# Decoder layers on one core: own-token term added at evacuation, last block in five stages

### Which function is being tuned?

```python
# layer 0, attention (16 heads of 16): S is a 16x16 state per head
kv = k[..., :, None] * v[..., None, :]
o  = einsum('bhk,bhkv->bhv', r, S + u[None, :, :, None] * kv)   # u: the own-token term
S  = d[..., None] * S + kv
# ... group norm, gate, FFN, cross attention, quantised FFN (hidden, then w_down) -> x3 = x2 + down
# layer 1, recurrent block on y1 = layernorm(x3)
delta = softplus(y1 @ W_delta + b_delta)
a     = mean over features of delta * A ;  h = exp(a) * h + mean(delta) * (B y1)   # 16 states
x4    = x3 + (h @ C + D * y1)
# layer 1, cross attention, one head of 256
q  = layernorm(x4) @ W + b
x5 = x4 + softmax(q @ ctx.T) @ ctx
# layer 1, quantised dense layer with per-token scales
out = x5 + int8_dense(layernorm(x5)) + bias
```

### Which lines change?

- `pass_a`: the product that put `cvT` into `o_bank` is gone, with its weight `by_value`; the first `pick` product of each half now opens the bank. The copy `ocT <- o_bank` moves from ScalarE to VectorE and becomes an addition with `cvT`, placed behind `head_rec(e, 7)`. The values' feature order becomes (k, h, j), and `v_scratch` is stored by two DMAs in place of one.
- Last block: five stages (e holds softmax's transpose, the product with the context and x5), a single ring of eight banks shared by all uses, a new order of work on every engine.
- There, the rounding of hidden values (`hr`) and the queries' bias (`qT`) move from VectorE to ScalarE; GpSimd's `dy = D*y1` and `res = x3 + dy` go: `D*y1` becomes products with a diagonal on TensorE, in the bank of `h @ C`, and x3 is kept by a DMA copy. x4 is copied by DMA for stage e, which also loads its own copy of the context.
- The second product for `dd` (with `a_mean`) goes; its factor is a per-state scale of ScalarE's exponential.

```diff
@@ pass_a @@
-            def outputs_out(a):                      # on ScalarE
-                act.wait_ge(*rS_used.at(a))
...
-                act.activation(ocT[:], o_bank[:], ACT.Copy).then_inc(o_free.sem, 1)
+            def outputs_out(a):                      # on VectorE
+                dve.wait_ge(*Dn.emptied("c", a))
+                dve.wait_ge(*rS_used.at(a))
...
+                dve.tensor_tensor(ocT[:], o_bank[:].rearrange("p (c t) -> p c t", c=C), cvT[:], ALU.add
+                                  ).then_inc(o_free.sem, 1)
...
                 if e is not None:
                     head_rec(e, 7)
+                if a is not None:
+                    outputs_out(a)
                 if s is not None:
                     own_token(s)
...
-                    if c == 0:
-                        pe.wait_ge(*Dn.emptied("c", b))
-                        if later(b):
-                            pe.wait_ge(*o_free.at(b - 1))
-                    pe.matmul(o_bank[:, cols_c], lhsT=by_value[:], rhs=cvT[:, c, :], start=True, stop=False)
+                    if c == 0 and later(b):
+                        pe.wait_ge(*o_free.at(b - 1))
                 pe.wait_ge(*rS_done.at(b, u + 1))
                 for k in range(NG):
                     ins = pe.matmul(o_bank[k * P // NG:(k + 1) * P // NG, cols_c], lhsT=pick[:, j, :],
-                                    rhs=rS[u % 2][:, k, :], start=False, stop=j == NJ - 1)
+                                    rhs=rS[u % 2][:, k, :], start=j == 0, stop=j == NJ - 1)
@@ last block: banks, DMAs @@
-            R0 = m2.ring("R0", 1, ["down", "y1T"])
-            R1 = m2.ring("R1", 2, ["z", "bx", "dd", "yo"])
-            R2 = m2.ring("R2", 3, ["cxT", "y2T", "q", "s", "pT", "pv"])
-            R3 = m2.ring("R3", 2, ["yqT", "out"])
+            R = Shared([m2.bank(f"R{n}") for n in range(8)], ...,
+                       [("z", B_), ("pT", E_), ("cxT", C_), ("pv", E_), ("bx", B_), ("yqT", D_), ("out", D_),
+                        ("y2T", C_), ("down", A_), ("q", C_), ("dd", B_), ("s", C_), ("yo", B_), ("y1T", A_)], B, 4)
...
+                        sp.dma_start(cxe[:], rows_of(ctx_d, e)).then_inc(cxe_in.sem, 16)
...
+                        sp.dma_start(res[:], x3[:]).then_inc(x3_kept.sem, 16)
...
+                        sp.dma_start(x4e[:], x4[:]).then_inc(x4e_in.sem, 16)
@@ last block: GpSimd @@
-                        pool.tensor_tensor(dy[:], y1[:], dvec[:].unsqueeze(1).to_broadcast([P, TT, D]), ALU.mult
...
-                        pool.tensor_tensor(res[:], x3[:], dy[:], ALU.add).then_inc(r_done.sem, 1)
@@ last block: ScalarE @@
+                    act.activation(hr[:], src, ACT.Copy, scale=inv[:, 1:2], bias=ROUND).then_inc(hr_done.sem, 1)
...
+                        ins = act.activation(qT[:, f, :], R.tile("q")[:, f * T:(f + 1) * T], ACT.Identity,
+                                             bias=cols[:, C + f:C + f + 1])
...
-                    act.activation(dA[:], R1.tile("dd")[0:NS, 0:T], ACT.Exp)
+                    act.activation(dA[:], R.tile("dd")[0:NS, 0:T], ACT.Exp, scale=a_col[:])
@@ last block: VectorE, order of a round (helpers named, bodies as before but for the moved operations) @@
+                    if d is not None: quantise(d)
+                    if c is not None: second_norm(c)
+                    if a is not None: quantise_hidden(a)
+                    if e is not None: attended(e)        # x5 = pv/sum + x4e, its statistics
+                    if d is not None: last_out(d)
+                    if a is not None: down(a)
+                    if b is not None: scan(b)
+                    if a is not None: first_norm(a)
+                    if c is not None: score_max(c)
+                    if b is not None: recurrent(b)       # x4 = yo + res, its statistics
@@ last block: TensorE, order of a round: z(b), pT(e), cxT(c), pv(e), bx(b), yqT(d), out(d), y2T(c), down(a),
   q(c), dd(b), s(c), yo(b), y1T(a) @@
-                            ins = pe.matmul(R1.tile("yo")[:, t * D:(t + 1) * D], lhsT=hs[:, t * P:(t + 1) * P],
-                                            rhs=cT[:], start=True, stop=True)
+                            for kc in range(C):
+                                part = R.tile("yo")[:, t * D + kc * P:t * D + (kc + 1) * P]
+                                pe.matmul(part, lhsT=hs[:, t * P:(t + 1) * P], rhs=cT[:, kc * P:(kc + 1) * P],
+                                          start=True, stop=False)
+                                ins = pe.matmul(part, lhsT=y1T[:, kc, t * P:(t + 1) * P], rhs=ddiag[:, kc, :],
+                                                start=False, stop=True)
```

More of the change, by code:

```diff
@@ L383, in store_v @@
                 sp.wait_ge(*Dn.emptied("v", b))
-                sp.dma_start(rows_of(v_d, b), vT[:]).then_inc(v_out.sem, 16)
+                for c in range(C):
+                    dst = one(v_d, b).rearrange("o (c q k) t -> c (o k) q t", c=C, k=NG)[c]
+                    sp.dma_start(dst, vT[:, c, :]).then_inc(v_out.sem, 16)
             def spread_v(b, u):
@@ L987, in set_up @@
                 for c in range(C):
-                    dve.tensor_copy(wv[:, c, :].rearrange("p (g j k) -> p g j k", j=NJ, k=NG),
-                                    wv_raw[:, c, :].rearrange("p (g k j) -> p g j k", j=NJ, k=NG)).then_inc(folded, 1)
+                    for n in range(C):
+                        dve.tensor_copy(wv[:, c, n * P:(n + 1) * P].rearrange("p (k h j) -> p k h j", k=NG, j=NJ),
+                                        wv_raw[:, c, n * P:(n + 1) * P].rearrange("p (h k j) -> p k h j", k=NG, j=NJ)
+                                        ).then_inc(folded, 1)
             def fold_gate():
@@ L1517, in pass_bc @@
         wqT = sb("wqT", [P, C, D], BF16)
-        a_mean, one_mean = sb("a_mean", [P, NS]), sb("one_mean", [P, NS])
-        cols = sb("cols", [P, 2 * C])
-        dvec, wscale, bias, dsrow = (sb(n, [P, D]) for n in ("dvec", "wscale", "bias", "dsrow"))
+        ddiag = sb("ddiag", [P, C, P])
+        a_col, one_mean = sb("a_col", [NS, 1]), sb("one_mean", [P, NS])
+        cols = sb("cols", [P, 3 * C])
+        wscale, bias, dsrow = (sb(n, [P, D]) for n in ("wscale", "bias", "dsrow"))
         ident, identb = sb("ident", [P, P]), sb("identb", [P, P], BF16)
@@ L1651, in _ @@
                     link(dve.tensor_scalar(s[:], s[:], scale[:, 0:1], None, ALU.mult))
+                dve.wait_ge(*W.emptied("vec", 0))
+                for f in range(C):
+                    dve.tensor_scalar(ddiag[:, f, :], ident[:], cols[:, 2 * C + f:2 * C + f + 1], None, ALU.mult)
             @block.tensor
@@ L1880, in pass_bc, with stages, body @@
             block = ctx2.enter_context(nc.Block())
+            def stages(k):
+                return [k - lag if 0 <= k - lag < B else None for lag in range(5)]
             def rounds(eng, body, steps=None):
[L1886 to L1892, removed]
-                    if steps:
-                        steps.loop(a, 4, B - 1)
-                    body(a, a - 1, a - 2, a - 3)
+                for k in range(5):
+                    if steps:
+                        steps.start()
+                    body(*stages(k))
+                with eng.Fori(5, B) as k:
+                    if steps:
+                        steps.loop(k, 5, B - 1)
+                    body(k, k - 1, k - 2, k - 3, k - 4)
                     if steps:
                         steps.end_loop()
-                body(None, B - 1, B - 2, B - 3)
-                body(None, None, B - 1, B - 2)
-                body(None, None, None, B - 1)
+                for k in range(B, B + 4):
+                    if steps:
+                        steps.start()
+                    body(*stages(k))
             @block.sync
             def _(sp):
-                def body(a, b, c, d):
+                def body(a, b, c, e, d):
                     if a is not None:
@@ L1975, in decay, with query_bias @@
+                def query_bias(c):
+                    if later(c):
+                        act.wait_ge(*R.filled("s", c - 1))
+                    act.wait_ge(*R.filled("q", c))
+                    for f in range(C):
+                        ins = act.activation(qT[:, f, :], R.tile("q")[:, f * T:(f + 1) * T], ACT.Identity,
+                                             bias=cols[:, C + f:C + f + 1])
+                    ins.then_inc(R.free_sem("q"), 1)
                 def decay(b):
-                    act.wait_ge(*R1.filled("dd", b))
+                    act.wait_ge(*R.filled("dd", b))
@@ L1992, in body @@
-                    if b is not None:
-                        z_parts(b, zr, ACT.Relu).then_inc(R1.free_sem("z"), 1)
-                        act.wait_ge(*R1.emptied("z", b))
-                        steps.link(act.activation(za[:], za[:], ACT.Exp, scale=-1.0))
-                        act.activation(za[:], za[:], ACT.Ln, bias=1.0).then_inc(zl_done.sem, 1)
-                    if d is not None:
```

(173 more changed lines are left out.)

269 lines of the change are left out of this document (108 added, 161 removed).

### What does the profiler show before the change?

The page is one execution under the profiler, slowest core; times in us unless marked ns, Lnnn a source line. Parts: engine busy times, 40 slices in busy tenths (PEclk is TensorE's granted clock), DMA queues, the critical chain, the costliest instruction groups (busy, mean ns, idle before and its releaser), DMA issues. The chain is left out here.

```text
span 2114.6 us, 32572 instructions
## 1 busy us (share of the span) xinstructions
PE 1835.4 (87%) x10172; PEld 1306.3 (62%) x10172; DVE 1598.1 (76%) x3107; ACT 1153.9 (55%) x2841; POOL 450.7 (21%) x324
## 2 busy tenths in 40 slices
PE   3579999999999999999999999999845657788885
PEld 2356777777777777777777777767632235555553
DVE  4988787887877878787787878763246957888886
ACT  1125656666666666666666656666744424334432
POOL 1122112121221212212131221111000023333332
PEclk8689999999999999999999999999977968888887
DMA  7422222222122221222222122200021100100010
GB/s 220 102 67 71 65 63 78 60 70 72 52 76 73 63 71 50 81 64 68 70 59 74 53 80 61 70 16 16 11 76 40 40 20 25 45 30 30 30 32 28
DMA packets 72125, 125.31 MB, mean 59 GB/s; under 512 B 5530, under 2 KB 52612, under 8 KB 71812
## 3 DMA queue, kind: packets, MB, share of 16 engines
q1 hardware_dynamic: 70628, 123.41, 20.7%
q10 hardware_dynamic: 1440, 1.18, 0.2%
HBM read 103.60 MB, written 16.78 MB: 57 GB/s over the span
## 5 line engine op out<-in xcount | busy, mean ns | idle before, releaser
L866 DVE TENSOR_TENSOR_SCAN a_state<-a_dT,a_state 128x256 f32<-128x256 f32 x512 | 352.2, 749 | 7.4 <-ACT a_dT L584 0.3
L466 POOL TENSOR_TENSOR a_rstd<-a_var,a_mhalf 128x2 f32<-128x2 f32 x80 | 111.1, 1388 | 846.4 <-DVE a_var L931 429.9
L634 ACT ACTIVATE a_ex<-a_S,a_nmax 128x256 f32<-128x256 f32 x512 | 238.3, 477 | 44.5 <-DVE a_nmax L942 42.8
L653 ACT ACTIVATE a_exT<-a_X 128x512 f32<-128x512 f32 x256 | 153.0, 598 | 189.6 <-PE a_X L1300 188.1
L942 DVE TENSOR_REDUCE a_nmax<-a_S 128x2 f32<-128x512 f32 x256 | 162.9, 677 | 116.6 <-PE a_S L1286 116.6
L643 ACT ACTIVATE a_ex<-a_ex,a_erec 128x256 f32<-128x256 f32 x512 | 217.1, 500 | 7.6 <-DVE a_erec L947 7.6
L858 DVE TENSOR_TENSOR a_state<-a_state,a_kT 128x1024 f32<-128x1024 f32 x128 | 162.9, 1273 | 13.3 <-DMA a_state<-v_scratch 13.2
L1300 PE MATMUL a_X<-a_ident,a_ex 128*128 128x128 f32 x1024 | 156.6, 276 | 12.0 <-ACT a_exT L653 9.0
L1315 PE MATMUL a_V<-a_exT,a_xv 128*64 128x256 f32 x1024 | 140.9, 396 | 30.0 <-ACT a_exT L653 29.5
L877 DVE TENSOR_TENSOR a_rS<-a_state,a_rT 128x1020 f32<-128x1020 f32 x128 | 155.6, 1216 | 8.6 <-PE a_O L1214 3.7
L1300 PEld LDWEIGHTS a_X<-a_ident,a_ex 128*128 128x128 f32 x1024 | 123.3, 141 | 50.0 <-issue 19.2
(11 more groups left out here) (296 smaller groups left out, 3624.1 us busy)
## 6 DMA issues: line engine op xcount, KB each, us to landing
a_state<-v_scratch SPq DMA_DIRECT2D x128, 512.0 KB
a_x<-in_x SPq DMA_DIRECT2D x16, 256.0 KB, 9.1
v_scratch<-a_vT SPq DMA_DIRECT2D x16, 256.0 KB, 2.3
a_xm<-in_x SPq DMA_DIRECT2D x16, 256.0 KB, 2.8
a_cx<-in_ctx SPq DMA_DIRECT2D x16, 256.0 KB, 2.9
a_xr<-a_xw SPq DMA_DIRECT2D x16, 256.0 KB, 2.4
x_scratch<-a_x SPq DMA_DIRECT2D x16, 256.0 KB, 6.0
y_scratch<-a_y SPq DMA_DIRECT2D x16, 256.0 KB, 2.2
```

The source lines that it names most:

```text
L634: ins = act.activation(ex[n % 4][:, t, :], s_bank[i][:, t * T:(t + 1) * T], ACT.Exp, bias=nmax[:, n, t:t + 1], accum_out=esum[:, n, t:t + 1])
L653: act.activation(exT[i][:], x_bank[:], ACT.Copy).then_inc(x_free.sem, 1)
L866: ins = dve.tensor_tensor_scan(state[u % 4][:, k, :], dT[:, u // NJ, :], state[u % 4][:, k, :], 0.0, ALU.mult, ALU.add)
```

### How long did it take before?

| | |
|---|---|
| time, median of 3 | 2116.87 us |
| profiled execution, its own time | 2116.28 us |
| its span in the profile | 2114.6 us |
| TensorE (PE) busy | 1835.4 us, 87% |
| VectorE (DVE) busy | 1598.1 us, 76% |
| ScalarE (ACT) busy | 1153.9 us, 55% |
| GpSimd (POOL) busy | 450.7 us, 21% |

### What was expected?

The prediction took TensorE to bound the first pass and a chain of VectorE and TensorE waiting for each other the last block. Gains of 4 and 40 us, together 44, gave 2117 - 44 = 2073 us, range 2045 to 2096.

### What happened to the run time?

Change in run time: +0.28%.

The changed kernel takes 2121.93 us (median of 13 runs, 2117.27 to 2127.35) beside 2115.64 us for the kernel before (13 runs, 2114.21 to 2120.5). The ratio is 1.0028, 95% interval [1.0019, 1.0037]: 4 to 8 us slower. The profiled execution took 2125.14 us, its span is 2123.4 us.

What follows compares the result with a forecast made beforehand.

Steps and rivals of the forecast that it cites:

- The step that failed: Last block: VectorE keeps 17.7 us of work plus 3 us idle, so a round takes 20.7 us, 3.6 less.
- VectorE's relief: Last block: VectorE loses rounding (1.0 us a round), queries' bias (0.9) and slowing by GpSimd (1 us), leaving 17.7 us.
- Fill and drain: Last block: 13 full rounds gain 47 us; one round more in fill and drain costs about 7 us, leaving 40.
- The first pass: First pass: TensorE loses 12 us of own-token products, the outputs' wait gives back 8 us, net about 4 us.
- The way to the other side that I named: Last block round stays 24.3 us, extra round paid fully, first-pass gain eaten: near 2140 us; slower by over 0.2%: 0.07.

### Why was the prediction wrong?

The forecast was 2073 us (range 2045 to 2096), faster by 44 us: 4 us from the first pass and 40 us from the last block. Measured: 2121.93 us, slower by a ratio of 1.0028 [1.0019, 1.0037].

- **The main cause: the product with D on TensorE.** The change lets TensorE add D*y1 into the recurrent block's output, and that takes back all that the rest of the last block's change gains. With D*y1 put back on GpSimd and nothing else undone but the DMA copy of x3, the kernel took 2080.36 us, 42 us less than the changed one; with the products left out and the DMA copy kept, 2074.87 us, 48 us less. The output product of the recurrent block has four records of 256 columns (1.13 us) before and sixteen of 128 columns (3.7 us) after, 2.6 us more in each of 16 rounds, 42 us.
- **The step that failed** is the sentence that made the round out of VectorE: 17.7 us of work left there, 3 us of idle time, so 20.7 us a round. The same row of the profile before gave TensorE 19.9 us a round (139.36 us in what I took for seven rounds), and the change takes four records a round from TensorE and adds twelve; no term of the sum held them. After the change a full round is 23.9 us, as it was before, and TensorE is busy 20.2 us of it (143.69 us in 170) and idle 3.7 us, waiting for results of VectorE and ScalarE in its fixed order. With D*y1 on GpSimd it is busy 17.3 us and idle 3.9, and a full round is 21.2 us; with the products left out it is 20.9 us. The round follows TensorE's work, with some 4 us of idle time that hardly changes, while VectorE's idle time goes from 7.1 to 2.6 us between these two kernels. TensorE's busy time alone would have been too short a limit.
- **What came out near the forecast** owes something to luck: the 20.9 to 21.2 us without the added records lie close to my 20.7, but my sum had VectorE set the round, and the run with more work on VectorE (next point) speaks against that for the changed kernel. No run tests which engine sets the round with D off TensorE.
- **VectorE's relief** was sized well enough: 119.46 us in 170 after, 16.8 us of a full round, where I had 17.7. But with TensorE setting the round no run shows a gain from it: putting the rounding of hidden values back on VectorE, 1.0 us a round, left the time where it was (2119.75 us).
- **Fill and drain:** I counted 13 full rounds at 3.6 us, 47 us, and put one round more at 7 us net, so 40 us for the last block. With D*y1 on GpSimd the fifteen rounds from the first to the last down projection gain 52.0 us (304.2 beside 356.2), and the drain from there to the last store gives back 14.8 us (71.8 beside 57.0), 37.2 us in all. In the changed kernel the rounds gain 11.6 us and the drain gives back 15.5. So the longer drain is the fifth stage's price and not the product's, and this term was not what failed.
- **The first pass:** I had 12 us of products taken from TensorE less 8 us of waits, 4 us net. Alone it brought 3.7 us (2113.05 us beside 2116.7 us, ratio 0.9978 [0.9970, 0.9987]). TensorE's wait for VectorE's sum is 0.45 us a round, where I had 0.5. The net came out, but the sum is not confirmed: in the trace of that run TensorE's busy time between 120 and 1340 us fell by 10.2 us and its waits grew by 10.1 us, 4.3 of them at another place, and the last block starts no earlier. Where the 3.7 us arise is open.
- **The way to the other side that I named** was that TensorE would wait in turn for VectorE and a round would stay at 24.3 us. The full rounds did stay (23.9 us before and after), but VectorE waited for TensorE: 18.8 us in seven rounds before the sum that makes x4.

So the change holds a gain of some 36 us (2080.36 us beside 2116.7 us) as long as D's product stays off TensorE. Which of its other parts (the fifth stage, the order of work, the shared banks, the operations moved off VectorE, the four records taken from TensorE) brings that gain was not measured apart.

### What carries over to other kernels?

When work moves between engines, write down the busy time per round of every engine after the move, and to each add the waits that its fixed order leaves; here that was 20.2 and 3.7 us for TensorE, and the relief of the busiest engine brought nothing while the next one was given more. Work added to an engine is paid in full where it stands between the last wait of a round and the first product of the next, whatever idle time the engine has elsewhere: here 2.6 us of records cost 2.7 us of each round. A pipeline stage more is paid once, in fill and drain, and here the drain grew by 15 us for 16 rounds.

### What did the runs show of the hardware?

Narrow products are dear. The timeline of the changed kernel, TensorE in one round, all fp32:

```profile
1909.16 1.99 PE L2206 MATMUL d_R<-d_y2T,c_wxT 128*128 128x256 f32 x8 [0.24 <-ACT d_y2T L1979]
1911.09 1.04 PE L2223 MATMUL d_R<-d_za,c_one_mean 128*16 128x256 f32 x4
...
1915.51 0.48 PE L2270 MATMUL d_R<-c_cT,d_hs 16*128 16x128 f32 x2 [1.21 <-DVE d_hs L2114]
1915.93 0.49 PE L2272 MATMUL d_R<-c_ddiag,d_y1T 128*128 128x128 f32 x2
...
1918.45 0.80 PE L2272 MATMUL d_R<-c_ddiag,d_y1T 128*128 128x128 f32 x2
...
1920.87 3.77 PE L2206 MATMUL d_R<-d_y1T,c_wdeltaT 128*128 128x256 f32 x8 [0.77 <-ACT d_y1T L1979]
```

Eight records of 256 columns start 1.93 us before the next group, 0.24 us each; two of 128 columns 0.42 us before it, 0.21 us each. Half the columns save an eighth of the time, so cutting the product with C into halves, as the change did to bring D's columns in, makes eight records of four: 1.7 us in place of 1.0, an estimate from these spacings. The loads of the weights, for the product with C (16 rows) and for that with D (128 rows), 1830 to 2000 us:

```profile
L2272 PEld LDWEIGHTS d_R<-c_ddiag,d_y1T 128*128 128x128 f32 x56 | 9.7, 217 | 3.7 <-issue 0.8
...
L2270 PEld LDWEIGHTS d_R<-c_cT,d_hs 16*128 16x128 f32 x56 | 8.7, 193 | 13.9 <-DVE d_hs L2114 11.3 <-issue 0.2
```

A load of weights of 16 rows takes 193 ns in the mean and one of 128 rows 217 ns, about the spacing of the narrow records. The Trainium skill's page "TensorE: Matmul & The Clock Gate", section "Back-to-back issue gap", says that the spacing of products is set by the weight load and the product together. The trace agrees as far as 0.21 and 0.24 us go: the spacing does not follow the columns alone. The Trainium skill's page "TensorE: Matmul & The Clock Gate", section "LDWEIGHTS (loading the stationary operand)", makes a load depend on the columns of the weights and not on the rows. In the trace 193 and 217 ns for an eighth of the rows and for all of them come close to that, but they are about twice the 107 ns, an estimate by that section's formula for 128 columns; the measurement decides.

The product with W_delta, of the same shape as the query product above, takes 3.77 us in place of 1.99. The granted clock by windows says why (from:to and length in us; busy time of TensorE, its weight loads, VectorE, ScalarE, GpSimd; granted clock, DMA share, GB/s):

```profile
1909.20:1911.00 1.80, 1.80 (x8) 1.40 (x8) 1.67 (x2) 0.00 (x0) 1.80 (x3) 1.00 0.00 0
1920.90:1924.40 3.50, 3.50 (x8) 2.68 (x9) 2.98 (x11) 1.30 (x1) 2.12 (x2) 0.50 0.20 75
1915.50:1918.40 2.90, 2.89 (x14) 2.06 (x14) 1.19 (x3) 1.02 (x4) 0.00 (x0) 0.99 0.29 88
```

The query product runs at 2.4 GHz, the product with W_delta at 1.2 GHz. Before it TensorE waited 1.21 us (for the scan), ran the narrow records at the full clock up to 1918.4 us, and was at the lower level from the last pair of them on (0.80 us in place of 0.49). The wait of 0.77 us (for the copy of y1T) came after the fall. The lower level costs this product 1.8 us in this round. It was nearly so before the change too (3.46 to 3.78 us for the same eight records in seven rounds), so it is not the change's loss.

One operation of VectorE can be slowed nearly fourfold and the kernel still gains. With D on GpSimd, VectorE's scaling of 128x256 by `yinv` takes 1354 ns in the mean, 350 ns in the changed kernel; in the timeline of the slow one it stands beside GpSimd's additions:

```profile
1913.88 1.27 POOL L1949 TENSOR_TENSOR d_res<-d_x,d_dy 128x512 f32<-128x512 f32 x1 [0.17 <-POOL d_dy L1944]
1913.96 2.62 DVE L2100 TENSOR_SCALAR d_y<-d_y,d_yinv 128x256 f32<-128x256 f32 x2
...
1915.10 1.33 POOL L1954 TENSOR_TENSOR d_rb<-d_x,c_bias 128x512 f32<-128x512 f32 x1
```

The Trainium skill's page "SBUF — State Buffer", section "Who interferes with whom", says that VectorE and GpSimd share ports under an exclusive lock, so that one waits for the other, and names operations like this one (tensor_scalar) among those that can take them. The 1354 ns fit that. That kernel is still the faster one by 42 us. Whether the slowed scaling has a part in the 5 us that it lies above the kernel without D, where the scaling takes 350 ns, is not shown.
